# State-space layer, then light and routed attention: the routing's descent and bit search move into the light attention's tile loop

**Trace summary.** How to read it: one execution, slowest core, us unless ns; L and a number is a source line. 1 busy time by engine, 2 the same in 40 slices (tenths; PEclk the granted TensorE clock), 3 DMA queues, 4 the chain that set the end, 5 groups by cost and what they waited for, 6 DMA issues and landing times. The chain is left out here.

```text
span 4820.3 us, 96222 instructions
## 1 busy us (share of the span) xinstructions
PE 4302.6 (89%) x37314; PEld 3602.6 (75%) x37314; DVE 3048.8 (63%) x5348; ACT 2012.4 (42%) x5052; POOL 970.6 (20%) x678
## 2 busy tenths in 40 slices
PE   6678756999999999999999998437999999999998
PEld 6577755888888888888888887426777777777787
DVE  4587845666666666666666664785655645546546
ACT  4333313444444444444444443404544534534434
POOL 0122200223222222222232222201101011111011
PEclk9998968999999999999999999557999999999999
DMA  6868741222222212112222112002012022012010
GB/s 219 230 167 220 193 138 49 62 63 62 63 62 63 62 54 68 62 58 63 63 62 62 60 47 97 0 0 53 17 38 52 8 49 43 16 47 45 14 40 12
DMA packets 322735, 335.69 MB, mean 70 GB/s; under 512 B 20848, under 2 KB 218736, under 8 KB 322288
## 3 DMA queue, kind: packets, MB, share of 16 engines
q1 hardware_dynamic: 243952, 262.35, 18.8%
q0 software_dynamic: 12288, 33.56, 3.3%
q10 hardware_dynamic: 66048, 33.56, 2.5%
HBM read 203.04 MB, written 76.02 MB: 58 GB/s over the span
## 5 line engine op out<-in xcount | busy, mean ns | idle before, releaser
L1206 POOL TENSOR_TENSOR l_prob<-l_prob,l_inv 128x768 f32<-128x768 f32 x256 | 424.1, 1678 | 1713.0 <-DVE l_inv L1181 1713.0
L1158 DVE TENSOR_REDUCE l_neg_max<-l_ps_s 128x4 f32<-128x768 f32 x256 | 233.2, 953 | 396.0 <-PE l_ps_s L866 361.4
L1001 ACT ACTIVATE l_prob<-l_ps_s,l_neg_max 128x192 f32<-128x192 f32 x1024 | 420.7, 443 | 0.8 <-DVE l_neg_max L1158 0.5
L2060 DVE TENSOR_REDUCE h_neg_max<-h_ps_s 128x1 f32<-128x1024 f32 x256 | 312.9, 1222 | 167.9 <-PE h_ps_s L1846 164.7
L1981 ACT ACTIVATE h_prob<-h_ps_s,h_neg_max 128x1024 f32<-128x1024 f32 x256 | 285.6, 1116 | 293.4 <-DVE h_neg_max L2063 293.3
L1119 DVE CUSTOM_DVE_ANT_0 l_dot_out<-l_x2n,w_rt 128x512 f32<-128x512 f32 x256 | 380.2, 1485 | 4.4
L1858 PE MATMUL h_ps_t<-ident,h_prob 128*128 128x128 f32 x2048 | 272.8, 276 | 14.4 <-ACT h_prob L1981 13.9
L1858 PEld LDWEIGHTS h_ps_t<-ident,h_prob 128*128 128x128 f32 x2048 | 228.3, 140 | 62.9 <-issue 27.7
L971 ACT ACTIVATE l_x2n<-l_xin,shift,rstd 128x512 f32<-128x512 f32 x128 | 103.9, 812 | 367.5 <-DVE l_dots L1119 365.7
L1870 PEld LDWEIGHTS h_ps_o<-h_probs_t,h_val 128*64 128x64 f32 x4096 | 220.9, 137 | 43.1 <-issue 37.0
L1870 PE MATMUL h_ps_o<-h_probs_t,h_val 128*64 128x128 f32 x4096 | 251.8, 276 | 0.0
(11 more groups left out here) (385 smaller groups left out, 11349.6 us busy)
## 6 DMA issues: line engine op xcount, KB each, us to landing
xin<-in_L_attn_x_dram SPq DMA_DIRECT2D x32, 1024.0 KB, 5.4
xg<-in_L_attn_x_dram SPq DMA_DIRECT2D x64, 512.0 KB, 10.0
toep_back<-taps_padded ACTq DMA_DIRECT2D x32, 1024.0 KB, 7.1
x<-xg SPq DMA_DIRECT2D x64, 512.0 KB, 7.2
l_xin<-x SPq DMA_DIRECT2D x128, 256.0 KB, 3.1
l_xres<-x SPq DMA_DIRECT2D x128, 256.0 KB, 3.2
l_val_side<-l_val SPq DMA_DIRECT2D x256, 128.0 KB, 3.1
out_dram<-l_res SPq DMA_DIRECT2D x128, 256.0 KB, 2.0
```

The lines of the kernel that those rows point to most:

```text
L1001: last = nc.scalar.activation(prob[t % 2][:, h, pair, :], ps_s[:, h, pair, BOTH], ACT.Exp, bias=neg_max[:, t % 2, h, pair:pair + 1], accum ...
L1158: nc.vector.tensor_reduce(neg_max[:, t % 2, h, :], ps_s[:, h, :, BOTH], AX_X, ALU.max, negate=True).then_inc(max_made, 1)
L1206: nc.gpsimd.tensor_tensor(mine, mine, spread(inv[:, t % 2, h, :], [1, PAIRS], [0, WIN + P]), ALU.mult).then_inc(p_normed, 1)
L2060: nc.vector.tensor_reduce(at, ps_s[i % 2][:, :, :].rearrange("p a k -> p (a k)"), AX_X, ALU.max, negate=True).then_inc(max_step, 1)
```

**Timings so far.**

- time, median of 3 runs: 4819.27 us (4818.73 to 4826.46)
- the profiled execution's own time: 4822.02 us
- its span in the trace: 4820.3 us
- mean granted TensorE clock: 0.936

**Task.**

```python
def coor_descent(s, k_eff):
    logk = jnp.log(jnp.float32(k_eff))
    def body(carry, _):
        a, b = carry
        a = logk - jax.nn.logsumexp(s + b, axis=-1, keepdims=True)
        b = -jax.nn.relu(s + a)
        return ((a, b), None)
    (a, b), _ = jax.lax.scan(body, (jnp.zeros_like(s[..., :1]), -s), None, length=50)
    return jnp.exp(s + a + b)

def route(x, routing_token, num_tokens, k_eff):
    s = jnp.einsum('bnd,rd->brn', x, routing_token)[:, 0]
    return jax.lax.top_k(coor_descent(s, k_eff), num_tokens)

x = x + ssm(layernorm(x))
y = layernorm(x)
light = light_attn(y, ln_g, ln_b, w_qkv_l, w_out_l)       # windows of 64, each sees its neighbours
sq, iq = route(y, rt_q, 512, 576.)
skv, ikv = route(y, rt_kv, 1024, 1152.)
routed = heavy_attn(y[iq], y[ikv], skv, ...) * sq          # null_q for tokens that are not chosen
out = x + light + scatter(null_q, iq, routed)
```

**Modification.** The statistics of a tile and its two routing dots no longer belong to the step of that tile. Eight tiles have their statistics ahead of the first step; from then on each group of four steps covers six tiles, so that all 128 are done in the first 80 steps. The dots are taken from the raw tile in `ahead`, a second copy read from `x2`, against routing tokens whose row mean has been subtracted, and they are scaled by the reciprocal deviation once all are there. The dots of the first eight tiles are taken in steps 8 to 15 from the copy loaded for the residual. The activation that wrote `x2n` is gone, and `xin` is two tiles deep instead of eight.

Between steps 79 and 80 a straight piece of code on all engines finishes the last statistics, scales and transposes the dots and sets up the descent. Steps 80 to 111 hold one or two rounds of the descent each (1.5 on average), step 112 the last one and the scores, and steps 113 to 127 two bits of the search each. Both routes go through each operation together, and one matmul sums both; its result lies in a bank that the light attention uses at other times of the step. The routing phase starts from the scores and the cut.

```diff
+                v.wait_ge(rest_in, 16 * 4)
+                nc.vector.tensor_reduce(rt_mean[:, :], w["rt"][:, :, :], AX_X, ALU.add).then_inc(dve, 1)
+                v.wait_ge(dve, RT_SUM)
+                nc.vector.tensor_scalar(rt_mean[:, :], rt_mean[:, :], 1.0 / DIM, None, ALU.mult).then_inc(dve, 1)
+                v.wait_ge(dve, RT_MEAN)
+                for r in range(2):
+                    last = nc.vector.tensor_scalar(w["rt"][:, r], w["rt"][:, r], rt_mean[:, r:r + 1], None, ALU.subtract)
+                last.then_inc(dve, 1)
...
 GT = 4
+FIRST = 8
+LOOK = 5
+STAT_AT = ((0, 1), (2,), (3, 4), (5,))
+SLOTS = 6
...
+        def steps(eng, body, between=None, looped=LOOK):
...
             for g in range(NCH):
-                body(g, g, lambda k, g=g: g - k >= 0)
-            with eng.Fori(1, BATCH - 1) as b:
+                body(g, g, lambda k, g=g: g - k >= 0, 0)
+            with eng.Fori(1, looped) as b:
                 for j in range(NCH):
-                    body(b * NCH + j, j, lambda k: True)
+                    body(b * NCH + j, j, always, b)
+            for g in range(looped * NCH, LOOK * NCH):
+                body(g, g % NCH, always, g // NCH)
+            if between is not None:
+                between()
+            with eng.Fori(LOOK, BATCH - 1) as b:
+                for j in range(NCH):
+                    body(b * NCH + j, j, always, b, True)
             for g in range(TILES - NCH, TILES + 11):
...
+        def rounds(g, j, b):
...
+            if not isinstance(g, int):
+                first = j // 2 * 3 + j % 2 * 2
+                return [("round", b * PER_SEQ + (first + n - LOOK * PER_SEQ)) for n in range(2 - j % 2)]
+            d = g - (TILES - NCH)
+            if d == 0:
+                return [("last", N_ITERS - 2), ("scores", 0)]
+            return [("bit", n) for n in (2 * d - 2, 2 * d - 1) if n < BIG_BIT]
...
+                def between():
+                    g = LOOK * NCH
+                    pe.wait_ge(r_handed, S_SCALED)
+                    pe.wait_ge(main1_kept, g - 8)
+                    for r in range(ROUTES):
+                        last = nc.tensor.transpose(ps_a[:, r * P:(r + 1) * P], s_all[:, r, :], ident[:, :])
+                    last.then_inc(r_turned, 1)
+                    pe.wait_ge(r_handed, MAX_MADE)
+                    nc.tensor.transpose(ps_a[0:ROUTES, 2 * P:3 * P], part_max, ident[:, :]).then_inc(r_turned, 1)
+                    pe.wait_ge(r_handed, MAX_WIDE)
...
+                def sum_over_blocks(to, kind, n):
...
+                    wait(pe, ready, n + 1)
+                    nc.tensor.matmul(to, blocks[:, :], sums, start=True, stop=True).then_inc(made, 1)
...
+                    if tasks:
+                        wait(pe, u3_kept, done(g - 3))
+                        sum_over_blocks(sum_all[0], *tasks[0])
...
+                    if len(tasks) > 1:
+                        wait(pe, main1_kept, g - 7)
+                        sum_over_blocks(sum_all[1], *tasks[1])
...
-                def layernorms(g, j, stats):
+                def layernorm(g, at, passes):
                     one = columns(g, 1)
-                    wait(act, stats_made, stats)
-                    wait(act, dot_step, 2 * g)
-                    nc.scalar.activation(x2n[:, :], xin[:, j % AHEAD, :], ACT.Identity,
-                                         scale=keep["rstd2"][:, one], bias=keep["shift2"][:, one])
-                    nc.scalar.activation(xn[:, :], xin[:, j % AHEAD, :], ACT.Identity,
+                    wait(act, x_in[at], passes)
+                    nc.scalar.activation(xn[:, :], xin[:, at, :], ACT.Identity,
                                          scale=keep["rstd23"][:, one], bias=keep["shift23"][:, one]).then_inc(x_normed, 1)
...
+                def exps_of_scores(n):
+                    wait(act, gap_made, n + 1)
+                    for r in range(ROUTES):
+                        last = nc.scalar.activation(s_all[:, r, :], gap[:, r, :], ACT.Exp, accum_out=sums[:, r:r + 1])
+                    last.then_inc(exp_made_r, 1)
+                def log_of_sums(at, n):
+                    wait(act, total_made, n + 1)
+                    nc.scalar.activation(log_sum, at, ACT.Ln).then_inc(log_made, 1)
...
+                    roots(1 + LOOK * NCH // GT)
+                    act.wait_ge(stats_made, 1 + LOOK * NCH // GT)
+                    nc.scalar.preload_act_table_set("natural_log_exp_and_others")
...
+                    if tasks:
+                        exps_of_scores(tasks[0][1])
+                        log_of_sums(sum_all[0], tasks[0][1])
...
+                    if len(tasks) > 1:
+                        if tasks[1][0] == "scores":
+                            last_exps()
+                        else:
+                            exps_of_scores(tasks[1][1])
...
+                    if len(tasks) > 1 and tasks[1][0] == "round":
+                        log_of_sums(sum_all[1], tasks[1][1])
+                    if not routing and j % GT == 0 and not (isinstance(g, int) and g == 0):
+                        roots(b * (NCH // GT) + (j // GT + 1))
...
-                def routing_dots(g, j):
-                    wait(v, x_normed, g + 1)
-                    for r in range(2):
-                        wait(v, dot_step, 2 * g + r)
-                        nc.vector.tensor_tensor_reduce(dot_out[:, :], x2n[:, :], w["rt"][:, r], 1.0, 0.0,
-                                                       ALU.mult, ALU.add, dots[:, r, j:j + 1]).then_inc(dot_step, 1)
...
+                def routing_dots(x_tile, count, to):
+                    for r in range(ROUTES):
+                        wait(v, dot_step, count + r)
+                        nc.vector.tensor_tensor_reduce(dot_out[:, :], x_tile, w["rt"][:, r], 1.0, 0.0,
+                                                       ALU.mult, ALU.add, to[r]).then_inc(dot_step, 1)
+                def look_ahead(j, b, which):
...
+                    for slot, k in tiles_ahead(j, b)[which:which + 1]:
+                        wait(v, ahead_in[slot], b * (16 * NCH // GT) + 16 * (j // GT + 2))
+                        nc.vector.bn_stats(bn[:, j // GT % 2, slot, :], ahead[:, slot, :]).then_inc(bn_made, 1)
+                        routing_dots(ahead[:, slot, :], dots_before(j, b, k), [dots[:, r, k:k + 1] for r in range(ROUTES)])
...
+                def new_gap(at=None):
+                    step(nc.vector.tensor_tensor(top, s_max, neg_a, ALU.min), at)
+                    for r in range(ROUTES):
+                        last = nc.vector.tensor_scalar(gap[:, r, :], s_t[:, r, :], neg_a[:, r:r + 1], top[:, r:r + 1],
+                                                       ALU.min, ALU.subtract)
+                    last.then_inc(gap_made, 1)
...
+                def new_a(n, at=None):
...
+                    wait(v, log_made, n + 1)
+                    nc.vector.tensor_scalar(neg_a[:, 0:1], log_sum[:, 0:1], top[:, 0:1], LOG_K[0], ALU.add, ALU.subtract)
+                    step(nc.vector.tensor_scalar(neg_a[:, 1:2], log_sum[:, 1:2], top[:, 1:2], LOG_K[1],
+                                                 ALU.add, ALU.subtract), at)
...
+                def try_bit():
+                    step(nc.vector.tensor_scalar(bit, bit, 1, None, ALU.logical_shift_right))
+                    step(nc.vector.tensor_tensor(cand, cut[:, :], bit, ALU.bitwise_or))
+                    for r in range(ROUTES):
+                        last = nc.vector.tensor_scalar(gap[:, r, :], s_all[:, r, :], cand[:, r:r + 1].bitcast(F32), 0.0,
+                                                       ALU.is_ge, ALU.add, accum_out=sums[:, r:r + 1])
+                    last.then_inc(counted, 1)
...
+                def between():
...
+                    divisors(first, SLOTS, groups * STAT_STEPS, groups + 1)
+                    v.wait_ge(stats_made, groups + 1)
+                    nc.vector.tensor_tensor(s_all, s_all, spread(keep["rstd2"][:, :], [0, ROUTES], [1, TILES]),
+                                            ALU.mult).then_inc(r_handed, 1)
+                    v.wait_ge(r_turned, S_TURNED)
+                    step(nc.vector.tensor_copy(s_t, ps_a[:, 0:ROUTES * P].rearrange("p (r t) -> p r t", r=ROUTES)))
+                    nc.vector.tensor_reduce(part_max, s_t, AX_X, ALU.max).then_inc(r_handed, 1)
...
+                    if tasks:
+                        do_task(*tasks[0], at)
+                    if not routing:
+                        look_ahead(j, b, 0)
...
-                        routing_dots(g + 1, (j + 1) % NCH)
-                    if live(-7):
-                        tile_stats(g + 7, (j + 7) % NCH, (g - j) * 2 + 16 * ((j + 7) // AHEAD + 1))
...
+                    if not routing:
+                        look_ahead(j, b, 1)
+                        if isinstance(g, int) and FIRST <= g < 2 * FIRST:
+                            late_dots(j)
...
+                    if len(tasks) > 1:
+                        do_task(*tasks[1], at)
...
```

(167 more changed lines are left out.)

271 lines of the change are left out of this document (112 added, 159 removed).

**Estimate beforehand.** TensorE was taken to pace the light attention, with a serial routing chain behind it. 4819 - 187.5 + 20 + 25 + 10 + 3 = 4689 us; it predicted 4688 us, range 4655 to 4730.

**Effect.** New time over old: 0.9656, so faster.

The changed kernel takes 4653.23 us (4651.03 to 4653.88) against 4819.0 us, a ratio of 0.9656, 95% interval 0.9643 to 0.9669. The profiled execution spans 4652.2 us against 4820.3 us.

A forecast was written before the change was run, and what follows sets the result against it.

The forecast's parts named there:

- what comes back: Costs set against the removed chain's gain: 20 us, 25 us, 10 us and 3 us.
- the first 80 steps: Light attention: 1.5 tiles of statistics and dots per step, 1.8 us more VectorE each, mostly hidden; 10 us for slipping steps.
- The removed chain: Routing phase, from the turned dots being read to the first mask: 187.5 us leave the path; list building stays.
- The stop between steps: Between steps 79 and 80: small dependent operations, the tail of VectorE's step before and refilling TensorE cost 20 us.
- Small sums: 79 sums inside TensorE's full stream, at most 0.36 us each as run at half the clock: 25 us.
- The start: The row mean's subtraction and one more tile of first statistics add 3 us.
- the strongest way to a slower kernel: Dots ahead of the maxima delay probabilities and bank freeing some 2 us in each of 80 steps; 4840 us.

**Why the prediction was right in its main cause and wrong in its costs.**

The prediction said 4688 us, within 4655 to 4730; the kernel took 4653.2 us. Direction and main cause were right; the time lay just below the range. The step that failed is the pricing of what comes back: 58 us of costs were set against the gain, and 12 us were measured. The largest miss among the costs is the term for the first 80 steps, 10 us of cost, where steps 10 to 79 became 6.9 us shorter; it took the price of a dot from a mean that held waits for GpSimd. The removed chain, the one term on the other side, was priced 18 us too high.

The main cause of the gain is that a serial chain left the path. Descent and bit search ran behind the light attention with TensorE nearly idle; now they run in steps that TensorE fills anyway. With the dots ahead but descent and bit search left behind the light attention, the kernel took 4795.5 us; with them in the steps 4653.2 us. The two profiled executions differ by 145.9 us: 169.7 us gained between the last light result and the first gather, 20.6 us paid in the steps that hold the rounds, 10.6 us in the stop between steps 79 and 80, and 7 us in stretches whose code is the same in both, nearly all of it in the heavy attention (1533.8 and 1526.4 us).

Term by term:

- **The removed chain, 187.5 us expected.** The chain vanished, but the stretch between the last light result and the first gather shortened by 169.4 us only. The list building, taken as unchanged, grew by 16.9 us. In the kernel before, GpSimd split the heavy weights while VectorE searched bits, and three one-column operations there took 4.0 to 4.4 us instead of 0.16. In the changed kernel the same three subtractions meet two casts and a subtraction, which take 4.7 to 5.1 us instead of 0.6 to 0.75. Without them the changed kernel took 4643.3 us and the kernel before 4807.9 us instead of 4817.9 us. This term took 187.5 us for the price of the work alone, where some 12 us of it were a collision that would follow the phase. GpSimd's smaller scalings of the weights, which also met the list building now (4.4 us), and a start 1.2 us later make up the rest.
- **The stop between steps, 20 us expected.** The prediction added VectorE's serial work between the two steps, the tail of its step before and the refilling of TensorE. It cost 10.6 to 11.1 us, about VectorE's serial work alone (11.6 us). TensorE stood still for some 11 us and then ran 4.5 us of work at half the granted clock; more than that did not come on top.
- **Small sums, 25 us expected.** These are the sums over all tokens that every round and every bit needs, one small matmul each in TensorE's stream. Against the kernel with the dots ahead alone they cost 20.6 us over 79 sums, 0.26 us each. The prediction took 0.36 us for a sum (79 of them make 28 us, and it set 25), but that was one record at half the clock, and a sum in float32 is two overlapping records: 0.59 us in the routing phase of before (28.8 us for 49 sums), 0.28 us in the steps at the full clock (21.8 us for 78). So two errors, half the sum and half the clock, nearly cancelled, which is luck. Between steps 80 and 127 TensorE was busy 820.9 us, and 802.7 us in the kernel before, so most of the cost is its own work. ScalarE and VectorE kept up: the sums' weight loads waited for ScalarE 1.5 us in all.
- **The steps after 80 without dots, not in the sum.** With the dots gone from them and no rounds in their place they took 803.7 us instead of 811.0, so 7.2 us were won. The prediction counted what the early steps take on and put what the late steps lose at nothing.
- **The first 80 steps, 10 us of cost expected.** Steps 10 to 79 became 6.9 us shorter, and TensorE's idle time in them fell from 17.8 to 10.8 us. The prediction added 1.8 us of VectorE per step at 1.485 us per dot. But that mean held the waiting for GpSimd: at the end of a step, where the dots stood, GpSimd multiplies the probabilities. Of the 256 dots before, 240 began during such a multiplication and took 1.54 us in the mean, the other 16 took 0.69 us. Most dots now stand after the residual's sum: 81 began during a multiplication (1.29 us) and 175 did not (0.68 us). So VectorE's busy time in these steps hardly rose, from 817.6 to 829.3 us, 0.17 us per step. With all the dots at the end of the step the kernel took 4725.0 us, 72 us more, 0.9 us for each of the 80 steps: VectorE copies the query late, TensorE waits 2.03 us for it once in four steps, and its granted clock is half for 3.4 us after most of these waits. So the danger that the prediction gave as the strongest way to a slower kernel, 2 us of delay per step by dots in VectorE's order, is real but less than half that size, and the place of the dots decides it.
- **The start, 3 us of cost expected.** The fill of the pipeline, up to the result of step 10, became shorter instead, by 5.8 us here and by 2.3 us in the kernel with the dots ahead alone, whose code there is the same. No run isolates why.
- **Nothing expected ahead of the light attention**, where the code is the same. That stretch took 691.5 us in the profiled execution before and 683.1 in the changed one, but 681.2 in the kernel before without GpSimd's three subtractions: a spread of 10 us in like code. The range's lower end, 33 us under the forecast, had no room for it beside costs that were all set too high.

Together: the forecast set 58 us of costs against the chain, the traces show 11.1 + 20.6 - 7.2 - 6.9 - 5.8 = 12 us, so 46 us less; the chain gave 18 us less than set; 8 us ahead of the light attention and 2.5 us in the heavy attention came by no change of code. With 0.6 us lost behind step 127 that is about 38 us, the distance between the 129.5 us of gain that the sum gave and the 168.1 us between the two spans. So one error, the chain priced too high, hid part of the other, the costs priced too high. And that the time fell under 4655 us is in part chance: without the 11 us in like code the gain would be 157 us, which gives an estimated 4662 us, inside the range.

The Trainium skill, in "SBUF — State Buffer", section "Who interferes with whom", states that VectorE contends with GpSimd when it has two inputs in SBUF and GpSimd reads SBUF, or when it is in a mode that uses both ports, and that the shared pair is an exclusive lock, which whichever issues first holds for its whole instruction. The traces agree: an operation of one column with two inputs, 0.16 us of work, ended with GpSimd's subtraction after 4.43 us, and a cast of one input took 5.06 us instead of 0.75, while a shift of one column and a comparison of 128x128 under the same subtractions kept their 0.15 and 0.35 us.

**What to carry to other kernels.**

A serial chain of small operations between two phases that fill TensorE belongs inside the earlier phase, if its inputs can be had early: here 49 rounds and 30 bits cost 21 us in the steps and 11 us for the stop, against 170 us. Read from the timeline, not from the mean, what an operation costs where it will stand, and what it will meet: the same dot took 0.68 us beside an idle GpSimd and 1.83 us beside its multiplication. When a phase is shortened, list what ran beside it on other engines, for that work will now meet something else. And read the price of a small matmul as busy time per call, not per record, at the clock of the place where it will stand.

**What was not expected of the hardware.**

GpSimd's two-input subtraction of 128x2048 held VectorE's operations on two SBUF tiles to its end, however small they were (4.43 us for one column), and casts too (5.06 us for 128x256), but not a shift of one column (0.15 us) or a comparison with a scalar (0.35 us). GpSimd's multiplication of 128x768 lengthened a dot from 0.68 to 1.83 us. With the dots at the end of the step, a stop of TensorE of 2.03 us cost more than its length: in 15 of 17 cases the granted clock was half for 3.4 us afterwards. And like code ahead of the change took 681.2 to 691.5 us in one profiled execution each, which is more than the uncertainty that the medians suggest.
